# Another order of turns for a decoder layer with self attention, cross attention and experts

**Profile.** How to read it: one execution, slowest core, us unless ns; L and a number is a source line. 1 busy time by engine, 2 the same in 40 slices (tenths; PEclk the granted TensorE clock), 3 DMA queues, 4 the chain that set the end, 5 groups by cost and what they waited for, 6 DMA issues and landing times.

```text
span 268.3 us, 7067 instructions; the slowest of 8 cores (267.2 to 268.3 us)
## 1 busy us (share of the span) xinstructions
PE 251.6 (94%) x2747; PEld 145.5 (54%) x2747; DVE 221.5 (83%) x466; ACT 201.2 (75%) x312; POOL 117.1 (44%) x199
## 2 busy tenths in 40 slices
PE   7599998899999999999999999999999899999994
PEld 3456555533434444534334364443432899999993
DVE  1878586599899999888999979989876496998885
ACT  3557854757677789899989868799998687996740
POOL 8037542536114813001003887578984077320342
PEclk9999999999999999999999999999999999999999
DMA  6964221032602787100000223413110400005001
GB/s 121 262 191 120 67 58 41 0 88 65 152 0 67 124 165 192 65 2 0 4 0 4 81 78 81 119 32 89 42 39 4 135 27 0 2 0 156 4 0 43
DMA packets 12769, 18.24 MB, mean 68 GB/s; under 512 B 2992, under 2 KB 6976, under 8 KB 12736
## 3 DMA queue, kind: packets, MB, share of 16 engines
q1 hardware_dynamic: 12592, 17.63, 26.2%
q10 hardware_dynamic: 144, 0.16, 0.3%
HBM read 15.05 MB, written 2.74 MB: 66 GB/s over the span
## 4 chain that ended last, share of the span: by engine, by line
PE 69%; DVE 17%; ACT 5%; DMA 3%; issue 3%; SPq 1%; POOL 0%; POOLq 0%; DVEq 0%
PE ps L285 69%; DVE m_raw_c L285 12%; DMA xT<-in_xt 3%; ACT pt L285 3%; DVE mx L285 1%; SPq L595 1%; DVE h_lo L285 1%; DVE fin L285 0%; DVE o_tok_s L285 0%; ACT qx L285 0%; ACT x1t L285 0%; DVE qk_part L285 0%; DVE bst_e L285 0%; DVE rest_q L285 0%; DVE rsum_s L285 0%
## 5 line engine op out<-in xcount | busy, mean ns | idle before, releaser
L285 DVE TENSOR_REDUCE m_raw_c<-ps 128x1 f32<-128x512 f32 (+1 forms) x208 | 124.3, 663 | 10.3 <-PE ps L285 9.7
L285 ACT ACTIVATE pt<-ps 128x1024 f32<-128x1024 f32 (+2 forms) x122 | 115.2, 982 | 17.2 <-PE ps L285 15.8
L285 PE MATMUL ps<-pt,vc 128*9 128x256 f32 (+1 forms) x832 | 61.1, 381 | 0.3 <-ACT pt L285 0.2
L285 PE MATMUL ps<-kx,qx 64*128 64x512 bf16 (+1 forms) x256 | 59.2, 335 | 2.1 <-DVE m_raw_c L285 0.8
L285 PE MATMUL ps<-qx,kx 64*128 64x256 bf16 (+1 forms) x416 | 47.7, 272 | 0.5 <-ACT pt L285 0.3
L285 PEld LDWEIGHTS ps<-kx,qx 64*128 64x128 bf16 x256 | 18.5, 93 | 35.7 <-DVE m_raw_c L285 14.7
L285 POOL TENSOR_TENSOR m_top<-mx,one 128x8 bf16<-128x8 f32 (+1 forms) x18 | 3.6, 202 | 67.7 <-DVE mx L285 67.6
L285 PEld LDWEIGHTS ps<-qx,kx 64*128 64x128 bf16 (+1 forms) x416 | 20.4, 95 | 18.0 <-ACT pt L285 8.8
L285 ACT ACTIVATE ht<-ps,wc 128x256 f32<-128x256 f32 x64 | 25.8, 471 | 2.7 <-PE ps L285 2.1
L285 PEld LDWEIGHTS ps<-pt,vc 128*9 128x9 f32 (+1 forms) x832 | 14.9, 89 | 22.9 <-issue 13.7
L285 DVE TENSOR_TENSOR h_lo<-ht,h_hi 128x512 fp32r<-128x512 f32 x32 | 23.7, 757 | 3.0 <-ACT h_hi L285 2.6
(11 more groups left out here) (163 smaller groups left out, 408.0 us busy)
## 6 DMA issues: line engine op xcount, KB each, us to landing
stage<-in_w SPq DMA_DIRECT2D x16, 256.0 KB, 2.8
kx<-ck_scr SPq DMA_DIRECT2D x16, 150.1 KB
ck_scr<-k_part SPq DMA_DIRECT2D x18, 128.0 KB, 3.2
comb_rows<-comb_scr SPq DMA_DIRECT2D x8, 256.0 KB, 4.3
kx<-ck_scr SPq DMA_DIRECT2D x16, 100.1 KB
ctx_t<-in_ctx SPq DMA_DIRECT2D x6, 256.0 KB, 9.0
kx<-ck_scr SPq DMA_DIRECT2D x16, 50.0 KB
rows<-in_rows SPq DMA_DIRECT2D x1, 512.0 KB, 8.6
```

The lines of the kernel that those rows point to most:

```text
L285: instruction = op(*args, **kwargs)
```

**Old kernel.**

- time, median of 2 runs: 269.96 us (269.82 to 270.09)
- profiled execution, its own time: 269.9 us
- its span, slowest core (all cores): 268.3 us (267.2 to 268.3)
- TensorE products busy: 251.6 us (94%)
- TensorE weight loads busy: 145.5 us (54%)
- Vector busy: 221.5 us (83%)
- Scalar busy: 201.2 us (75%)
- GpSimd busy: 117.1 us (44%)
- granted TensorE clock, mean of a core: 0.998 to 1.0

**Task.**

```python
B, S, SE, D, H, FF, E, K = (2, 256, 256, 128, 16, 512, 8, 2)   # S, SE come as 256 and 1601

def _attn(q_in, k_in, v_in, wq, bq, wk, bk, wv, bv, wo, bo, causal):
    Q = (q_in @ wq + bq).reshape(Bq, Sq, H, HD)
    Kp = (k_in @ wk + bk).reshape(Bq, Sk, H, HD)
    V = (v_in @ wv + bv).reshape(Bq, Sk, H, HD)
    scores = jnp.einsum('bqhd,bkhd->bhqk', Q, Kp) / jnp.sqrt(jnp.float32(HD))
    if causal:
        scores = jnp.where(mask, scores, -jnp.inf)
    a = jax.nn.softmax(scores, axis=-1)
    o = jnp.einsum('bhqk,bkhd->bqhd', a, V).reshape(Bq, Sq, Dm)
    return o @ wo + bo

def _moe(x, rw, rb, w1, b1, w2, b2):
    router_weights = jax.nn.softmax(xf @ rw + rb, axis=-1)
    topw, topi = jax.lax.top_k(router_weights, K)
    topw = jax.nn.softmax(topw, axis=-1)
    combine = jnp.zeros((T, E), xf.dtype).at[jnp.arange(T)[:, None], topi].add(topw)
    h = jax.nn.gelu(jnp.einsum('td,edf->etf', xf, w1) + b1[:, None, :], approximate=False)
    eo = jnp.einsum('etf,efd->etd', h, w2) + b2[:, None, :]
    return jnp.einsum('etd,te->td', eo, combine).reshape(x.shape)

x = _layernorm(x + _attn(x, x, x, ..., True), ln1_g, ln1_b)
x = _layernorm(x + _attn(x, encoder_output, encoder_output, ..., False), ln2_g, ln2_b)
x = _layernorm(x + _moe(x, router_w, router_b, e_w1, e_b1, e_w2, e_b2), ln3_g, ln3_b)
```

**Change tried.** The string `ORDER` is replaced by another one with the same letters, each as often. What each step does is unchanged; the order in which each engine comes to its steps changes, and with it the bank that `place` deals to a step and the counts that the waits name.

```diff
 ORDER = """
-aaavmibikmmkrrmmrrmmmkktvdtmtssmmssuuxxxxtssmuuymxmymqxssmxxduumymuuyt000t00t00ssmxs00xvmks0yxuummmqvmmxmsxmmu
-duytxxmmummssmmmksmummmuyxtmmmsssmmxyumssxxsmzz0mssmmmmuumxmdu11dmtexxmssssmmumkssmmuummxkdumssssmmyzzmxxumsss
-smmummssxxmummx1mmssssm1xxummtummxxssmmussyxmmxxsxsuxmmssummussmssmummuup1mmssvssmssmme11uxuummxxssmmu1mssmmss
-xmxutmssmuxxmssmmuummssssdyx1vvxxmmsseummuvmsssmmsuxx1msuxxmssxsmmxumummssssmmum1xssmumssmtumsmsuummmsxxsxuuym
-sssexxxxxmmxsumssxmumsxmsumssmumssssmmdxuumxmssmussmmummssssxmmuutssmmuummwxxswsmuysxxsmmsxxsexuxmmssumssmmexe
-eusmssswwmmumssmuumssmmxxuuxmmssssmmummss22xtuwwwm2ssmssmmuumssmmsusmmssummumssxwwxssxmmuummssmssmyuxxuxxxxxxm
-ssmmuumxxmssssmmummmssu2twssm2uussxm2xmmwwsszummxssssuyuuss2mmmssxusxxxsmmxu2mmswssms2uumxxxss22tuussxxmssm2mu
-xxxmwssussmmussuysmmmmsssuussus2suxx2xxsstussusswwcxxxussssyuxuss22uxssussc2222uuuxxx2y33h333h3hz3hhj33zz333hh
-h3jhjh333hh33jj3hh3hjhhhj3hhjhhhhjjhjhhhjhhjhjjhooojooozzzzzzoooo
+aaammivbimkmrmkrrrmdmmkvttmtxsmkxsmsuxxumsstqsmmmyuusmsuuxxmyxmyuxuyt000t00tx00ssxms00vkms0yuumxmmvmmmxsmxuymq
+utxdmmmumdssmmmxkmmummyutmsmxsmmsmxysusmdz1dxsmszx0mummssmummux1mtsmxssmmumssmxdxsksemmuummukmsysmmzzxmsumssmx
+smusmmssxuxmsx1mmmmssxms1uxmmtummsssmxxmyusmmssuxmxmssummspsumsmxxsummuuxmsmsvs1m1xmsssm1xuuxummmsssmue1msxssm
+mumxtxxsmmsduymssmxmuummssss1vvmmussmxxmuvexxmsssmmus1msumsssxmmumsumsmsmxsumxxms1smuxmsmstuxmsmsuumxmmesxsyuu
+msssxmmsxuxmsmsxumxsmxxxsumssmumxsmsssmuuxmmssmusmsssmummmmsswuudxtssmxmueuwmxmesmsyssuemmxssummsxesumssxmxumm
+ssusmxwsmwmsxxsuummsmxsuummsssuxmmmxsmsxms22tums2msssmmuwwmssmuwmsumxsmswxmsumsmsuwssmmumsumsmsmsuxuyxmxssmmux
+xumxmssssmxmummmxssxxxuw2ts2s2mwuussmmwssm2xzxummssssmuuuxssmyssmuxmsmxsuxxx2mmsmsssxu2uxmxss2tussmmsw22smuums
+suxxsxsmumssmwumsmxxy2ssxmsuuxssuxssxusstu2ss2sxsxuwxusswy2xcssuuxss22us2sussu2uxxxuc2y33h33h3h33hhj33zzz33hh3
+h33jhhj3h3hjj33h3hj3hhhj3jhhhhhjhhhhjjjhhhhjhjjhoojoooooozzzzozzo
 """
```

**After the run.** About level: a run takes 0.38% more time than it did.

| | before | after |
|---|---|---|
| time, median | 269.95 us (30 executions) | 271.38 us (31 executions) |
| ratio to before, with its 95% interval | | 1.0038 (1.0025 to 1.0052) |
| profiled execution, its own time | 269.9 us | 271.28 us |
| its span, slowest core | 268.3 us | 269.7 us |
| TensorE products busy | 251.6 us | 254.0 us |

The new string is slower by 0.4%, about 1.0 us by the ratio and 1.4 us in the profiled executions. The forecast was 267.2 us. The medians hold the executions in which the chip was in its slower state (1 of 30 before, 7 of 31 after), and the ratio leaves them out.

The account below looks back on a forecast made before the run. In cross attention TensorE, Vector and Scalar were taken as close to full, each limiting in turn; the experts as bound by TensorE. 270.0 - 2.8 - 1 + 1 = 267.2 us, range 262.0 to 274.0.

Parts of the forecast that it names:

- Busy times should stay and any gain or loss is idle time: Whole kernel: the same instructions are issued, only their order on each engine moves, so only idle time can change.
- A third of Vector's 8.3 us of idle time in cross attention, 2.8 us: Cross attention, 60 to 200 us: alternating score halves and maxima products cuts Vector's wait ahead of maxima, saving 2.8 us.
- Latency chains from 30 to 60 us, 1 us: From 30 to 60 us: maxima and key stores issued earlier cut TensorE's 2.3 us of idle time, saving 1 us.
- The experts keep TensorE full whatever the order, so nothing moves there: Experts: TensorE is busy 22.00 of 22 us, so the new order neither gains nor loses time.
- New stalls where a turn is too early, about 1 us: No place named: steps whose turn now comes too early stall, adding about 1 us.
- The way to the other side that it named: Split score halves delay exponentials; TensorE's 33.4 us wait ahead of key weights grows a sixth, 275.6 us; over 2% slower: 0.14.

**Why the prediction was wrong, and where.**

**The main cause.** The new order is 0.4% slower because it gains 1.5 us up to 177 us and loses 3.4 us behind that: 1.3 us among the experts, 1.0 us at the end of cross attention, 0.9 us in the last store and 0.1 us ahead of it (distances in the traces, medians of the cores; the median core's span grows by 1.8 us and the slowest core's by 1.4 us). With the experts alone put back in the old order the kernel took 269.89 us, level with before (ratio 0.9991); with everything behind step 717 of 945 (near 178 us) put back it took 268.81 us (ratio 0.9944), faster than before. The prediction said 267.2 us, and so missed the direction, though its range of 262 to 274 us held the time.

**"Busy times should stay and any gain or loss is idle time."** This did not hold where it mattered. With the same products TensorE's busy time grew by 1.8 us on the median core (251.6 to 253.4 us), as much as the span, since a product that waits is shown longer: of 0.60 us between two neighbours among the experts, where 0.12 us is usual, only 0.22 us show as idle. And two operations of Vector, the same in both kernels, took 1.36 us before and 2.15 us after because of what GpSimd did beside them (below). A sum of idle times could show neither.

**A third of Vector's 8.3 us of idle time in cross attention, 2.8 us.** This is the largest term and it failed. Vector's idle time ahead of the maxima was 8.3 us before and 8.2 us after. From the first exponential to the 95th, 150 us of work in which the new string breaks pairs all over, the distance fell from 150.00 to 149.68 us: 0.3 us in place of 2.8. From 110 to 150 us Vector's share of the chain of waits went from 31.7% to 12.2%, with hardly any time to show for it. A cap is not an estimate: nothing in the rows said that a third of it would come.

**Latency chains from 30 to 60 us, 1 us.** The size was right by luck and the place wrong. The first exponential came 1.19 us earlier, and with the new front and the old rest the whole kernel was 0.6% faster than before. But that exponential starts at 28 us before and 26.8 us after, so the gain was complete before the stretch that the prediction looked at began. From it to the 13th exponential, near 55 us, the distance was 26.85 and 26.84 us, and TensorE's idle time from 30 to 60 us was 2.3 and 2.2 us. Which of the moves ahead of 28 us does it was not tried.

**The experts keep TensorE full whatever the order, so nothing moves there.** This step failed too. The row was true (22.00 of 22 us busy from 240 to 262 us, before and after), but it covers a stretch behind the routing of item 1. That routing, a chain of small steps which ends in the weights that combine the experts' outputs, runs beside expert work from 215 to 237 us through Vector and GpSimd. The new string puts two expert outputs ahead of two routing steps, so GpSimd makes two additions (1.57 us) ahead of the routing's exponential, and TensorE comes to the transpose of the combination weights before they are there; and it puts an expert output right behind that transpose, without products to fill in while Vector finishes the low half of the hidden rows. From the first to the last gelu it took 44.99 us before and 46.31 us after. With the routing steps put first again it took 45.74 us (270.88 us in all), and with the expert output moved as well 45.25 us. TensorE walks one list in order, so it lost 1.3 us in a stage whose later part the window shows full; of these, 0.57 and 0.49 us are shown by the two moves and 0.26 us are left.

**New stalls where a turn is too early, about 1 us.** The kind was right and the size was not: 2.3 us, of which 1.32 us are among the experts, 0.63 and 0.39 us at the end of cross attention. The 0.63 us is Vector's normalisation of item 0. In the new order it comes 0.2 us into a GpSimd operation of 1.27 us and its two operations take 2.15 us; moved behind one more maximum it comes 0.9 us into it, takes 1.44 us, the stretch from exponential 95 to 106 falls from 13.02 to 12.42 us and the kernel from 271.38 to 270.75 us. The same two operations for item 1, with no GpSimd operation under way, take 0.35 and 0.34 us. The Trainium skill, SBUF — State Buffer, "Who interferes with whom", says that Vector in a mode that uses two ports, which a `tensor_scalar` can enter, shares a pair of ports with GpSimd as an exclusive lock: whoever issues first holds it for the whole instruction, and the other is fully blocked. The trace agrees: each of the two operations ends 0.1 us after a GpSimd operation that was under way. Of the 0.39 us it is shown only that it belongs to the order behind step 717: with the old order from there the stretch from exponential 106 to the last took 15.49 us, as before.

**What the prediction left out: the end.** Behind the last normalised rows nothing in the plan differs, yet that stretch grew from 2.34 to 3.26 us. Merging streams in another order changes how many waits each engine needs as instructions of their own: in the traces Vector has 107 that its sequencer handles alone before and 106 after, and Scalar 131 and 132. With 107 an instruction fetch of 8192 bytes starts 0.2 to 0.5 us ahead of the last store, with 106 it starts 0.2 to 0.7 us into it, and with 105 (new front, old rest) it starts 2.3 us behind. Of the eight kernels measured, the long tail is there in all four with 106 (3.08 to 3.26 us) and in none of the four with 107 or 105 (2.21 to 2.46 us). Adding one wait for Vector that was already due, with no other change, took the end from 3.26 to 2.46 us and the kernel from 271.38 to 270.85 us. So it is Vector's count that places the fetch, and the store is long just where the fetch falls into it: its packets are through in 0.6 to 0.9 us where no fetch falls into it, and in 1.2 to 1.7 us where one does. The Trainium skill, Runtime: NRT & Kernel Launch, "Instruction fetch mechanics", says that each sequencer fetches its instructions through a DMA queue of its own in blocks of 16 KiB and that the cost is mostly hidden. In these traces only one instruction queue moves packets of 16384 bytes; the fetch in question comes on another, whose packets are of 8192. The traces don't name the engines of either. Under the last store the cost of this fetch, 0.8 to 0.9 us, isn't hidden.

**The way to the other side that it named.** It saw TensorE's wait ahead of key weights growing by a sixth, from splitting score pairs. That wait grew from 33.4 to 36.2 us, a twelfth, but the stretch up to 177 us became shorter all the same. It is idle time of the weight loads, which overlap the products, and so no measure of what TensorE loses. The losses were not where the prediction looked for them.

**What stays open.** 0.12 us between the last gelu and the last rows goes with the expert order (9.34 us with the old one). How 0.39 us arises at 190 to 206 us, the last 0.26 us among the experts, and what ahead of 28 us saves 1.2 us, was not taken apart. Nor were the single changes tried together.

**What to carry to other kernels.**

When an order is changed everywhere, busy shares and idle sums say little; match the n-th event of each stream in the two traces and read the distance between events, and each loss stands in a window of some microseconds. Before a forecast that an engine is full and so can't lose, look for a second, thin chain that runs beside it (routing here) and ask at which step the full engine waits for it, and what stands behind that step. Small Vector operations on SBUF are worth placing against long GpSimd operations, and the last store is worth a look at what else the DMA engines do in that microsecond.

**What was not expected of the hardware.**

A single instruction more or less in Vector's stream decides whether an instruction fetch falls under the last store, and that is worth 0.8 us (3.26 against 2.46 us), 0.3% of the kernel. The fetch is one packet of 8192 bytes that took 0.3 to 0.8 us; the store's last packets come about 0.9 us later with it. Also, most stretches of one order repeat to 0.01 us over kernels: exponential 95 to 106 took 13.02 us (median of the cores) in five kernels that share that order. One stretch didn't: from the first to the 95th exponential it took 149.93 us with one wait instruction more at the start, and 149.65 to 149.69 us in the six other kernels with the new front.
